# Local attention: where the value and query-key products stand in TensorE's order

### Which function is being tuned?

```python
def local_attention(q, k, v):
    b, h, n, d = q.shape
    w = WINDOW
    nw = n // w
    ...
    bk2, bv2 = (look(bk), look(bv))
    ...
    sim = jnp.einsum('bhwie,bhwje->bhwij', bq, bk2) * QK_SCALE
    sim = jnp.where(mask, -jnp.finfo(sim.dtype).max, sim)
    attn = jax.nn.softmax(sim, -1)
    out = jnp.einsum('bhwij,bhwje->bhwie', attn, bv2)
    return out.reshape(b, h, n, d)

def attn_layer(x, Wqkv, qs, ksc, Wo):
    ...
    qkv = x @ Wqkv
    q, k, v = jnp.split(qkv, 3, -1)
    ...
    q = l2norm(q) * qs
    k = l2norm(k) * ksc
    ...
    q = q * cos * scale + rotate_half(q) * sin * scale
    ...
    out = local_attention(q, k, v)
    out = out.transpose(0, 2, 1, 3).reshape(b, n, INNER)
    return out @ Wo
```

### What was edited?

TensorE's turn becomes: mask and score products, transposes of query and key, output product, then value and query-key product alternating by tile (value tile 0, query-key tile 0, value tile 1, query-key tile 1), transposes of the probabilities, small attention products. The wait for the value's copy moves from the next turn to ahead of the second transpose of the probabilities. On ScalarE the square moves from the turn's start, at lag 3, to behind the value's copy, at lag 2, and the wait for the attention products moves behind both.

```diff
@@ TensorE
-                    if has(2):
-                        u, hp, a = place(b0, k, 2)
-                        slot = (k - 2) % 16 // 8
-                        if reused(2, 2):
-                            pe.wait_ge(rotated, u - 1)
-                        for t in range(TPS):
-                            mm = pe.matmul(bank[a][:, t * 2 * P:(t + 1) * 2 * P], xT[:, slot, t * P:(t + 1) * P], w[:, hp, 0:2 * P],
-                                           start=True, stop=True)
-                        mm.then_inc(qk_made, 1)
...
-                    if has(1):
-                        pe.wait_ge(v_ready, place(b0, k, 1)[0] + 1)
                     if has(9):
                         pe.wait_ge(probT_ready, place(b0, k, 9)[0] + 1)
...
+                    if has(2):
+                        u, hp, a = place(b0, k, 2)
+                        if reused(2, 2):
+                            pe.wait_ge(rotated, u - 1)
+                    if has(0) and reused(0, 1) and not has(9):
+                        pe.wait_ge(v_ready, place(b0, k, 0)[0])
+                    if has(0) and place(b0, k, 0)[1] == 0:
+                        pe.wait_ge(xT_ready, BS + sequence_of(b0, k, 0) + 1)
+                    for t in range(TPS):
+                        if has(0):
+                            v_slot, v_pair = k // 8 % 2, place(b0, k, 0)[1]
+                            mm = pe.matmul(VA[:, t * P:(t + 1) * P], xT[:, v_slot, t * P:(t + 1) * P], w[:, v_pair, 2 * P:3 * P],
+                                           start=True, stop=True)
+                            if t == TPS - 1:
+                                mm.then_inc(v_made, 1)
+                        if has(2):
+                            qk_slot = (k - 2) % 16 // 8
+                            made = pe.matmul(bank[a][:, t * 2 * P:(t + 1) * 2 * P], xT[:, qk_slot, t * P:(t + 1) * P], w[:, hp, 0:2 * P],
+                                             start=True, stop=True)
+                            if t == TPS - 1:
+                                made.then_inc(qk_made, 1)
                     if has(8):
                         u, hp, a = place(b0, k, 8)
                         pe.wait_ge(prob_ready, u + 1)
                         for t in range(TPS):
+                            if t == 1 and has(0):
+                                pe.wait_ge(v_ready, place(b0, k, 0)[0] + 1)
                             mm = pe.transpose(PB[:, t * P:(t + 1) * P], prob_n[:, a, t].rearrange("p h c -> p (h c)"), core.ident[:])
                         mm.then_inc(flipped, 1)
...
-                    if has(0):
-                        u, hp, a = place(b0, k, 0)
-                        slot = k // 8 % 2
-                        if hp == 0:
-                            pe.wait_ge(xT_ready, BS + sequence_of(b0, k, 0) + 1)
-                        for t in range(TPS):
-                            mm = pe.matmul(VA[:, t * P:(t + 1) * P], xT[:, slot, t * P:(t + 1) * P], w[:, hp, 2 * P:3 * P],
-                                           start=True, stop=True)
-                        mm.then_inc(v_made, 1)
@@ ScalarE
-                    if has(3):
-                        u, hp, a = place(b0, k, 3)
-                        act.wait_ge(qk_made, u + 1)
-                        if reused(3, 2):
-                            act.wait_ge(summed, u - 1)
-                        nc.scalar.activation(square[:, a], bank[a], ACT.Square).then_inc(squared, 1)
...
-                    if has(9):
-                        act.wait_ge(attended, place(b0, k, 9)[0] + 1)
                     if has(0):
                         u, hp, a = place(b0, k, 0)
                         act.wait_ge(v_made, u + 1)
...
+                    if has(2):
+                        u, hp, a = place(b0, k, 2)
+                        act.wait_ge(qk_made, u + 1)
+                        if reused(2, 2):
+                            act.wait_ge(summed, u - 1)
+                        nc.scalar.activation(square[:, a], bank[a], ACT.Square).then_inc(squared, 1)
                     if has(9):
                         u, hp, a = place(b0, k, 9)
+                        act.wait_ge(attended, u + 1)
```

### What did one profiled run look like?

One profiled execution on the slowest core, in us unless ns is written; L12 is line 12 of the kernel. 1 busy time (PEld: TensorE's weight loads), 2 busy tenths in 40 slices (PEclk: granted clock), 3 DMA queues, 4 the chain that ended last, 5 costly groups with the idle time before them and its releaser, 6 DMA issues. The chain is left out here.

```text
span 6307.4 us, 216388 instructions
## 1 busy us (share of the span) xinstructions
PE 5601.7 (89%) x81523; PEld 4594.8 (73%) x81544; DVE 4404.4 (70%) x10828; ACT 3370.6 (53%) x9441; POOL 2577.0 (41%) x2581
## 2 busy tenths in 40 slices
PE   5855589969998999899989999999999859898988
PEld 2243456648886888788778877887788758898988
DVE  6648477768886888688868877887788753333333
ACT  2624246646664666466656655665566524444444
POOL 0000034437772777377637754775577400000000
PEclk9975789989998999999999999999999979898989
DMA  0000000012221222122212221222122100000000
GB/s 14 1 8 3 13 1 1 1 34 65 65 66 41 65 65 65 43 65 65 59 49 66 65 69 38 66 65 62 46 65 66 55 18 0 15 0 15 0 15 13
DMA packets 258352, 241.54 MB, mean 38 GB/s; under 512 B 57536, under 2 KB 251728, under 8 KB 254688
## 3 DMA queue, kind: packets, MB, share of 16 engines
q1 hardware_dynamic: 257632, 230.77, 13.7%
HBM read 39.73 MB, written 2.10 MB: 7 GB/s over the span
## 5 line engine op out<-in xcount | busy, mean ns | idle before, releaser
L1686 POOL TENSOR_TENSOR w_rope<-w_by_cos,w_by_sin 128x512 f32<-128x512 f32 x768 | 976.2, 1271 | 78.2 <-DVE w_by_sin L1618 78.1
L1680 POOL TENSOR_TENSOR w_unit<-w_rope,w_inv_norm 128x512 f32<-128x512 f32 x768 | 800.7, 1043 | 277.6 <-issue 228.6
L1514 PE MATMUL banks<-w_w,w_xT 128*128 128x256 f32 x3072 | 801.5, 384 | 11.9 <-DVE w_by_sin L1618 11.7
L1732 ACT COPY w_v<-banks 128x256 f32<-128x256 f32 x768 | 285.8, 372 | 975.4 <-PE banks L1593 975.4
L1617 DVE TENSOR_TENSOR w_by_cos<-banks,w_cos 128x512 f32<-128x512 f32 x768 | 530.8, 691 | 273.1 <-ACT w_square L1703 267.0
L1670 POOL TENSOR_TENSOR w_prob_n<-w_prob,w_inv_total 128x256 f32<-128x256 f32 x768 | 480.1, 625 | 532.2 <-DVE w_inv_total L1653 523.9
L2208 ACT ACTIVATE m_hid<-banks,m_bias 128x256 f32<-128x256 f32 x1024 | 429.1, 470 | 383.3 <-PE banks L2175 376.8
L1514 PEld LDWEIGHTS banks<-w_w,w_xT 128*128 128x128 f32 x3072 | 529.8, 192 | 58.5 <-DVE w_by_sin L1618 17.4
L2238 DVE SCALAR_TENSOR_TENSOR x<-banks,m_comb,x 128x128 f32 (+1 forms) x512 | 156.0, 346 | 589.3 <-PE banks L2185 589.3
L1593 PE MATMUL banks<-w_w,w_xT 128*128 128x128 f32 x3072 | 550.5, 302 | 7.8 <-ACT w_xT L1694 5.0
L1583 PEld LDWEIGHTS banks<-w_probT,w_v_win 64*64 64x64 f32 x24576 | 429.0, 134 | 128.5 <-issue 127.9
(11 more groups left out here) (432 smaller groups left out, 11500.2 us busy)
## 6 DMA issues: line engine op xcount, KB each, us to landing
w_v_win<-w_v SPq DMA_DIRECT2D x2688, 64.0 KB, 2.0
w_v_win<-w_v SPq DMA_DIRECT2D x384, 32.0 KB, 1.9
w_w<-in_r_w SPq DMA_DIRECT2D x7, 1536.0 KB, 7.6
m_w<-in_m_w SPq DMA_DIRECT2D x8, 1024.0 KB, 5.9
w_wo<-in_r_wo SPq DMA_DIRECT2D x7, 1024.0 KB, 8.0
g_w<-in_g_w SPq DMA_DIRECT2D x6, 384.0 KB, 3.1
out_x<-x SPq DMA_DIRECT2D x1, 2048.0 KB, 8.7
g_w<-in_g_w SPq DMA_DIRECT2D x6, 192.0 KB, 2.9
```

What stands on the lines that cost most here:

```text
L1514: mm = pe.matmul(bank[a][:, t * 2 * P:(t + 1) * 2 * P], xT[:, slot, t * P:(t + 1) * P], w[:, hp, 0:2 * P], start=True, stop=True)
L1680: nc.gpsimd.tensor_tensor(unit[:, a].rearrange("p (g f) -> p g f", f=HD2), rope[:, a].rearrange("p (g f) -> p g f", f=HD2), inv_norm[:, a, ...
L1686: nc.gpsimd.tensor_tensor(rope[:, a], by_cos[:, a], by_sin[:, a], ALU.add).then_inc(roped, 1)
```

### How long did it take before?

| what | before |
|---|---|
| median of three runs | 6306.48 us (6304.77 to 6309.07) |
| profiled execution: its time, its span | 6309.2 us, 6307.4 us |
| TensorE (PE) busy | 5601.7 us, 89% |
| weight loads (PEld) busy | 4594.8 us, 73% |
| VectorE (DVE) busy | 4404.4 us, 70% |
| ScalarE (ACT) busy | 3370.6 us, 53% |
| GpSimd (POOL) busy | 2577.0 us, 41% |
| mean granted TensorE clock | 0.933 |

### What did the forecast say?

The prediction took TensorE to bound the local attention, busy 99.53 of 100 us. Its terms, -92 + 38 + 123 + 18, sum to +87 us, giving 6393 us, slower, with a range of 6270 to 6470.

### Did it help?

Change in run time: +1.2%.

The changed kernel takes 6382.5 us (median of four runs, 6381.07 to 6384.75), the kernel before in runs beside it 6307.77 us (6304.77 to 6309.34): the ratio is 1.012, 95% interval 1.0104 to 1.0136. It is slower by 75 us, and the forecast was 6393 us.

What follows compares the result with a forecast made beforehand.

Steps and rivals of the forecast that it cites:

- TensorE sets the pace, the others count only where it waits: In the local attention TensorE is busy 99.53 of 100 us; each 0.1 us a turn is 77 us of the end.
- Behind the output product the value product loses its exposed weight load, -92 us: TensorE's value product, moved behind the output product, sheds about 0.12 us of exposed weight load a turn: -92 us.
- The masks take the place behind the small products and expose a load there, +38 us: The masks' product, now behind the small attention products, exposes part of a weight load, estimated at 0.05 us: +38 us.
- The second transpose waits 0.16 us a turn for the value copy, +123 us: TensorE's second probability transpose stalls for ScalarE's value copy, 0.16 us a turn with the weight load behind the wait: +123 us.
- Every eighth turn the wait for xT grows, +18 us: Transposes already waiting for xT lose the query-key product in between; the wait grows 0.2 us in 90 turns: +18 us.
- The forecast's way to the other side: Value copy back in time, alternation hides all weight loads, only the 92 us saved remain: near 6215 us; chance of faster 0.25.

### Why was the prediction right?

The forecast was 6393 us, slower, and the kernel took 6382.5. The main cause is the one that it named: TensorE, which sets the pace, now waits in nearly every turn for ScalarE's copy of the values, because the wait was moved to between the two transposes of the probabilities. With that wait alone moved behind both transposes the kernel took 6286.8 us, 96 us less and faster than before (6309.6 in the same runs). With the alternation alone undone, so that the value product ends 0.43 us earlier, it took 6277.1 us. The square's new place on ScalarE has no part in it: with the square alone put back the time stayed at 6384.6 us. ScalarE's other move, the wait for the attention products behind the value copy, was not run by itself.

- *TensorE sets the pace, the others count only where it waits.* Right: VectorE's busy share went from 88.53 to 92.09 of 100 us with the change and back to 86.89 with the square put back, and that last step did not change the time.
- *Behind the output product the value product loses its exposed weight load, -92 us.* Right, somewhat too large: value and query-key products took 1.415 us a turn before and 1.313 after, 768 x 0.102 = 78 us. The load is what was exposed: behind the small attention products it started only with the first of the value product's four passes, and the second pass started 0.21 us after the first, where the next ones followed after 0.11. Behind the output product the load starts 0.11 us ahead, and the second pass follows after 0.11 us too. In one piece behind the output product the value product took 0.44 us, against 0.55 before. Further on in the turn the first load of the query-key product starts 0.11 us ahead of its first pass, while the value product still runs, and its four loads are busy 0.73 us beside 0.87 us of streaming. The Trainium skill, TensorE: Matmul & The Clock Gate, section "Architectural detail: the array is 16× 32×32, not 1× 128×128", says that TensorE's queue can pull weight loads ahead of products that still run. The trace agrees for these loads; behind the small products the value product's first load was not pulled ahead.
- *The masks take the place behind the small products and expose a load there, +38 us.* Mis-sized: their stretch grew from 0.20 to 0.21 us, some 8 us. There the second bf16 pass of the masks starts 0.07 us after the first instead of 0.06, so 0.01 us was lost where the fp32 value product lost 0.10.
- *The second transpose waits 0.16 us a turn for the value copy, +123 us.* Right in kind and nearly in size: the stretch grew by 0.138 us, 720 waits make 99 us, and 96 us came back when the wait was moved. The parts were others, so the size is partly luck. In the median of the turns from 1450 to 3900 us the weight load with the wait starts 0.05 us after the copy's end, where the forecast took 0.15 for the hand-over. The second transpose starts 0.19 us after the first instead of 0.11, which is 0.08 of the loss. The other 0.06 follows behind it: the small products start 0.26 us after the second transpose instead of 0.20, and for that the forecast had 0.02.
- *Every eighth turn the wait for xT grows, +18 us.* In these turns the front transposes the next sequence, and ScalarE copies it to xT. The mechanism was right, the size too small: the wait grew from 13.1 to 55.9 us, by 43. The forecast put the growth at 0.2 us a time; it was 0.48. The query-key product (0.87 us) no longer stands between the front and the transposes of query and key that wait, while ScalarE still does two other copies ahead of those of xT. With the front alone moved ahead of the transposes of the probabilities the kernel took 6311.3 us.

With the measured sizes the sum is -78 + 8 + 99 + 43 = +72 us, for +75 measured. The forecast's four terms were off by 14, -30, -24 and 25 us, which leaves -15 together: that the total came so near is partly that they cancel. The forecast's way to the other side (the copy back in time, 6215 us) asked too much: with the copy back in time the kernel took 6277 to 6287 us, above all because the wait for xT remains (43 us), and because the gain is smaller and the masks cost their 8 us. The moved wait and the moved front were not run together.

### What carries over to other kernels?

When a product on the bounding engine is moved, work out two times from the trace: what it gains from its new neighbours, and how long its result has left until the wait on it. Here 0.54 us of TensorE's work (the second query-key tile, 0.43, and one transpose, 0.11) stood between the value product and the transpose that waited, and the copy was back 0.57 us after the product, plus 0.05 us to the waiting load. That was just too little, and moving the wait by one transpose turned +75 us into -23. A wait belongs directly ahead of the instruction that has the conflict. Alternating two products is not free either: it ends the first one later, here by 0.43 us.

### What did the runs show of the hardware?

A VectorE operation of eight elements a row took up to 1.22 us. The clamp of the norms (a tensor-scalar operation on 128x8) has a median of 327 ns before, 578 ns after the change and 329 ns with the square put back (1700 to 1900 us). In the timeline of the changed kernel it is short when it starts ahead of GpSimd's big addition, and when it starts during the addition it ends 0.02 to 0.03 us behind it:

```profile
1805.31 0.17 DVE L1648 TENSOR_SCALAR w_norm<-w_norm 128x8 f32<-128x8 f32 x1
...
1805.39 1.27 POOL L1689 TENSOR_TENSOR w_rope<-w_by_cos,w_by_sin 128x512 f32<-128x512 f32 x1
...
1817.14 1.27 POOL L1689 TENSOR_TENSOR w_rope<-w_by_cos,w_by_sin 128x512 f32<-128x512 f32 x1
...
1817.72 0.72 DVE L1648 TENSOR_SCALAR w_norm<-w_norm 128x8 f32<-128x8 f32 x1
...
1821.13 1.27 POOL L1689 TENSOR_TENSOR w_rope<-w_by_cos,w_by_sin 128x512 f32<-128x512 f32 x1
...
1821.67 0.75 DVE L1648 TENSOR_SCALAR w_norm<-w_norm 128x8 f32<-128x8 f32 x1
```

GpSimd ends at 1818.41 and 1822.40, VectorE at 1818.44 and 1822.42. From 1450 to 3900 us of this trace 339 of 499 clamps start during the addition; they take 254 to 1228 ns, and every one ends 24 to 31 ns after it. The other 160 take 170 to 273 ns. Before the change it is the same: 449 of 510 start during the addition and end 24 to 32 ns after it, and the other 61 take 170 to 173 ns. Not every VectorE operation is held up so: the reduction that writes the norms overlaps the addition too and keeps its 667 to 680 ns.

The Trainium skill, SBUF — State Buffer, section "Terms", says that VectorE and GpSimd share a pair of ports which one holds for a whole instruction while the other is blocked. That fits these ends, but no run here took the addition away, so the ports as the cause are not shown. What is shown is that VectorE's busy time rose without more work and without a cost, so a busy share can't be read as work done.
